# A three-part decoder layer on one core: wider stack loads, one reciprocal store a group, the end of the quantisation on ScalarE, and a later wait in the output product

## The chip, the cores and the metric

The kernel runs on one core of one Trainium2 chip. A core has TensorE (matmul, with its weight loads shown apart as PEld), VectorE (DVE), ScalarE (ACT), GpSimd (POOL) and SyncE (SP), which here only issues DMAs; 16 DMA engines move the data. The metric is the device time of one execution in microseconds (us). The kernel before took 1116.17 us, the median of 3 runs from 1114.91 to 1116.53.

## The reference

For 16 batches of 256 tokens by 256 channels three blocks follow each other, each with a residual sum and a layer norm behind it (no scale, no shift):

```
x = norm(x + self_attention(x))       # 16 heads of 16, causal; rotation of q and k by head index
x = norm(x + cross_attention(x, ctx)) # 16 heads of 64, causal, a linear bias by distance; ctx is 256x256 a batch
x = norm(x + quantised_linear(x))     # 256 -> 256
```

Attention is softmax(q k^T * scale + mask) v, then an output projection. The quantised linear layer does, for each token (row):

```
scale = max(max|x|, 1e-6) / 127
x_q   = clip(round(x / scale), -128, 127) as int8
out   = (x_q @ weight_q^T) * scale * weight_scale + bias
```

All inputs and the output are float32, except the int8 weights.

## The kernel before

**Stages.** The program is written out by hand, engine by engine, with semaphores between them. Each engine runs `body(i)` for i from -1 to 17, and each body has 32 steps t. In steps 0 to 15 the 16 heads of self-attention of batch i are worked on, in steps 16 to 31 the 16 heads of cross-attention of batch i-1. Beside them stand units of other work, by the table UNITS (L48): projections q, k, v for the next batch, the output product o2 of batch i-2 (steps 6 to 9), its quantised layer (xqT at 18, ffn at 21), and so on. There is no planner: the order is the order of the code.

**One head.** TensorE computes the scores (L1098 for self-attention, L1105 for cross-attention), VectorE masks them and takes the row maximum (L856), ScalarE takes the exponential and the row sums (L703), TensorE transposes the result (L1116), VectorE copies it to SBUF (`copy_turned`, L895), and TensorE multiplies it with the values for a group of heads (`times_v`, L1148).

**Self-attention's scores in bf16.** q and k are split into three bf16 parts each (high, middle, low), and six products of parts are summed in one matmul over 96 rows: the six slots of `q_st` and `k_st` hold 16 rows each, with the part order of Q_PARTS = (0, 0, 0, 1, 1, 2) and K_PARTS = (0, 1, 2, 0, 1, 0). The parts are written by ScalarE and GpSimd (`qk1`, `parts`), stored to DRAM by `store_parts` (L459), and read back into the slots by `load_stack` (L471), six DMAs of 16 partitions by 8 KB for q and six for k. The first scores of a batch (L1098, t=0) wait for all of them (L1090).

**Reciprocals of the row sums.** For a group (16 heads of self-attention, 4 of cross-attention) VectorE inverts the sums and transposes them (L872 to L879) into `recip_t`, SP stores them to DRAM (`store_recip`, L438, four DMAs of 32 or 8 partitions), waits until they have landed, and reads them back spread over partitions (`spread_recip`, L450, 8 or 2 DMAs). VectorE then multiplies the group's output with them (`divide_values`, L889, at the steps in DIVIDED: t=21 for self-attention, t=25, 29, 1 and 5 for the four groups of cross-attention). GpSimd splits the products of cross-attention into a high and a low half (L550, L552, steps in SPLIT_STEPS), and `y2_split` counts those halves, 8 a batch.

**The output product.** `o2_piece` (L1068 to L1083) runs as four pieces at t=6 to 9: a piece takes one half of the tokens and four of the eight channel chunks, three matmuls a chunk. Piece 0 waits for `y2_split` of the first two groups (chunks 0 to 3), piece 1 for all four groups (chunks 4 to 7).

**The quantisation.** On VectorE: row maxima and scales at t=14, `divide` at t=15 (L839, twice 128x256: times the inverse scale, plus the number ROUND = 1.5 x 2^23, which rounds), `quantise` at t=16 (L845: less ROUND, max with -128; L847: min with 127, written as bf16). GpSimd's sum L580 at t=17 waits for L839. TensorE transposes xq at t=18 (L1060).

**SP's order in a body.** All DMAs of the loop are issued by SP in this order: store of the last cross-attention group of the body before ("-4"), the loads of x_in, xT_raw and cT_raw, the spread of group -4, store and spread of the self-attention group (8), `store_parts` of q and k, store and spread of group 16, `load_stack` of q, store and spread of group 20, `load_stack` of k, the store of the output, store and spread of group 24. A wait in this list holds up everything behind it.

Of the kernel before, what the change touches and what calls it, by code (L numbers as in the profile page):

```python
# [23 lines left out]
P = 128  # L24
# [14 lines left out]

Q_PARTS = (0, 0, 0, 1, 1, 2)  # L40
K_PARTS = (0, 1, 2, 0, 1, 0)

# [156 lines left out]
def build(nc, x, xT_in, cT_in, w_attn, bqk, bqk_swapped, bv1, w_proj, b_proj, wq, bq, wk, bk, wv, bv, wo, bo,  # L199
# [11 lines left out]
    with ExitStack() as stack:  # L211
# [36 lines left out]

        rel_mask = sb("rel_mask", [P, T])
        minus_half = sb("minus_half", [P, QT])  # L250

# [124 lines left out]
        SETUP = SCALED + 2 + 4 + 2  # L376
        STACK_LOADS = 2 * SLOTS
        PARTS = 6
# [31 lines left out]
        def _(sp):  # L410
# [19 lines left out]
            def store_recip(i, first):  # L430

                if not head_of(i, first):
                    return
                o, k, heads = out_parity(first), kind_of(first), group_heads(first)
                sp.wait_ge(recip_turned, out_use(i, first)[0] + 1)
                rows = recip_dram[o].rearrange("h (q b r) -> b (h q) r", q=QT, r=32)
                for m in range(4):
                    sp.dma_start(rows[m, 0:2 * heads], recip_t[32 * m:32 * m + 2 * heads, o]).then_inc(recip_stored[k], 16)  # L438

            def spread_recip(i, first):  # L440

                if not head_of(i, first):
                    return
                o, k, heads = out_parity(first), kind_of(first), group_heads(first)
                sp.wait_ge(recip_stored[k], 64 * groups_done(i, first))
                wait(sp, y2_split, 2 * splits_done(i, first))
                rows = recip_dram[o].rearrange("(a e) t -> a (e t)", e=2)
                parts_of = P // (heads // 2)
                for m in range(heads // 2):
                    sp.dma_start(recip[m * parts_of:(m + 1) * parts_of, o], rows[m].partition_broadcast(parts_of)  # L450
                                 ).then_inc(recip_loaded[k and 1 + o], 16)

            def store_parts(i, n):
# [3 lines left out]
                if there(i):  # L457
                    wait_alone(sp, stacks_loaded, 16 * SLOTS * 2 * b)
                sp.dma_start(parts_dram[n].rearrange("l p c t -> p l (c t)"),  # L459
                             parts[:, n].rearrange("p l c t -> p l (c t)")).then_inc(parts_stored[n], 16)  # L460

            def load_stack(i, n):

                b = i + 1
                st, order = ((q_st, Q_PARTS), (k_st, K_PARTS))[n]
                wait_alone(sp, parts_stored[n], 16 * b + 16)

                if there(i):
                    sp.wait_ge(scores_ready, head_of(i, H - 1)[3] + 1)
                for s in range(SLOTS):  # L470
                    sp.dma_start(  # L471
                        st[s * D1:(s + 1) * D1].rearrange("d h t -> d (h t)"),
                        parts_dram[n, order[s]].rearrange("(d h) c t -> d (h c t)", d=D1),
                    ).then_inc(stacks_loaded, 16)

            def body(i):
                store_recip(i, -4)
                if there(i + 1) and there(i):

# [5 lines left out]
                if there(i):  # L485
                    if there(i - 1):
                        wait_alone(sp, cT_split, 2 * (i - 1) + 2)
                    sp.dma_start(cT_raw[:], tiles(cT_in[i])).then_inc(cT_loaded, 16)
                spread_recip(i, -4)
                store_recip(i, 8)  # L490
# [25 lines left out]
        def _(pool):  # L516
            pool.sem_inc(out_stored, 16)
            nc.gpsimd.memset(minus_half[:], -0.5)
            nc.gpsimd.memset(recip_h[:], 0.0)
            nc.gpsimd.memset(v1[:], 0.0).then_inc(setup_pool, 1)  # L520
# [105 lines left out]
        def _(act):  # L626
# [23 lines left out]
            def unit(i, what):  # L650
# [35 lines left out]
                elif what[0] in "qk":  # L686
# [7 lines left out]
                    done.then_inc(taken, 1)  # L694

            def body(i):
                for t in range(STEPS):
                    if head := head_of(i, t):
# [3 lines left out]
                        for q, (lo, hi) in enumerate(((0, P), (P, SC))):  # L702
                            done = nc.scalar.activation(probs[:, t % HEAD_SLOTS, lo:hi], masked[:, t % 2, lo:hi],  # L703
                                                        ACT.Exp, bias=neg_max[:, t % 2, q:q + 1], scale=-1.0,
                                                        accum_out=sums[:, kind - 1, h, q:q + 1])
                        done.then_inc(probs_ready, 1)
                    for what in units_at(i, t):
                        unit(i, what)
# [10 lines left out]
        def _(dve):  # L719
# [114 lines left out]
            def divide(b):  # L834
# [3 lines left out]
                for q in range(QT):  # L838
                    nc.vector.tensor_scalar(x_div[:, q], x2[:, q], x_inv[:, q:q + 1], ROUND, ALU.mult, ALU.add  # L839
                                            ).then_inc(xq_steps, 1)  # L840

            def quantise(b):

                dve.wait_ge(xq_steps, 4 * b + 2)
                nc.vector.tensor_scalar(x_div[:], x_div[:], ROUND, -128.0, ALU.subtract, ALU.max).then_inc(xq_steps, 1)  # L845
                dve.wait_ge(xq_steps, 4 * b + 3)
                nc.vector.tensor_scalar(xq[:], x_div[:], 127.0, None, ALU.min).then_inc(xq_steps, 1)  # L847

# [107 lines left out]
        def _(pe):  # L956
# [111 lines left out]
            def o2_piece(i, m):  # L1068
# [6 lines left out]
                if m == 1:  # L1075
                    pe.wait_ge(y2_split, 8 * (i - 2) + 8)
                steps = [(k, w, s) for k in range(half * chunks, (half + 1) * chunks) for w, s in PRODUCTS]
                for n, (k, w, s) in enumerate(steps):
                    done = nc.tensor.matmul(proj_bank[bank_n][:, q * C:(q + 1) * C],  # L1079
                                            y2T_hl[s][:, k, q * P:(q + 1) * P], wo_hl[w][:, k],  # L1080
# [156 lines left out]
```

## Time and profile before

| what | us |
|---|---|
| median of 3 runs | 1116.17 |
| profiled execution, its own time | 1122.2 |
| its span in the profile | 1120.2 |
| TensorE busy | 994.6 |
| VectorE busy | 839.3 |
| ScalarE busy | 707.2 |
| GpSimd busy | 377.7 |

The page counts the matmuls as busy time with modelled ends. Its chain of work that ended last is 57% TensorE, 13% DMA, 12% VectorE and 8% SP's issues. The granted TensorE clock of the whole execution was 0.976 of full speed. Times in the trace are counted from the span's start; an idle time in square brackets is that of the engine just before the instruction, with what ended it.

### The profile page before, as it was taken

To read this page: it belongs to the slowest core of one execution; us is meant where nothing else is said; L and a number is where in the kernel's file an instruction comes from. 1 tells how busy PE (TensorE), PEld (TensorE's weight loads), DVE (VectorE), ACT (ScalarE), POOL (GpSimd) and SP (SyncE) were. 2 spreads that over 40 slices of the span, in tenths; PEclk is the share of its full clock that TensorE was granted. 3 is DMA by queue.
4 is the path that set the end of the run, shared out by engine and by line. 5 is a ranking of instruction groups with operands and counts; after the bars stand their busy time and mean duration, and the time that the engine had idled before them with its cause. 6 is when DMAs were issued, how large, how long until landed. Compare 5 with 4: busy or idle time off the path is not lost.

```text
span 1120.2 us, 27514 instructions
## 1 busy us (share of the span) xinstructions
PE 994.6 (89%) x8728; PEld 827.2 (74%) x8728; DVE 839.3 (75%) x3363; ACT 707.2 (63%) x2608; POOL 377.7 (34%) x407
## 2 busy tenths in 40 slices
PE   3468989999999999999999999999999999999882
PEld 3356778787878778787877788787877878787752
DVE  2734677878787786978787797878788787878483
ACT  2636767676666767676676767676676767666350
POOL 2531333333242433434243433324243333322321
PEclk9689999999999999999999999999999999999996
DMA  8533241505133150515234150514234150511010
GB/s 271 101 67 58 67 96 40 131 5 123 50 78 95 52 121 9 128 38 112 61 77 96 40 133 8 120 48 103 71 75 98 33 124 10 123 31 40 20 44 15
DMA packets 63087, 84.27 MB, mean 75 GB/s; under 512 B 17632, under 2 KB 48480, under 8 KB 59872
## 3 DMA queue, kind: packets, MB, share of 16 engines
q1 hardware_dynamic: 62512, 82.51, 31.2%
q8 instruction: 71, 1.16, 0.4%
q14 instruction: 72, 0.59, 0.2%
q10 hardware_dynamic: 432, 0.01, 0.0%
HBM read 65.17 MB, written 17.30 MB: 74 GB/s over the span
## 4 chain that ended last, share of the span: by engine, by line
PE 57%; DMA 13%; DVE 12%; SPq 8%; issue 5%; POOL 3%; ACT 2%; DVEq 0%; POOLq 0%; ACTq 0%
PE proj_bank L991 14%; PE probsT_bank L1116 9%; PE proj_bank L999 8%; PE out_bank L1148 7%; PE proj_bank L1079 7%; PE score_bank L1105 6%; DMA recip_dram<-recip_t 5%; DMA recip<-recip_dram 5%; DVE masked L856 4%; PE proj_bank L1006 3%; DMA k_st<-parts_dram 3%; DVE probsT L895 3%; SPq L438 2%; PE score_bank L1098 2%; SPq L471 2%
## 5 line engine op out<-in xcount | busy, mean ns | idle before, releaser
L703 ACT ACTIVATE probs<-masked,neg_max 128x128 f32<-128x128 f32 (+1 forms) x1024 | 457.5, 451 | 273.9 <-DVE neg_max L856 271.5
L895 DVE COPY probsT<-probsT_bank 128x384 f32<-128x384 f32 x512 | 259.7, 548 | 55.4 <-PE probsT_bank L1116 54.5
L1116 PE MATMUL probsT_bank<-ident,probs 128*128 128x128 f32 x1536 | 218.5, 278 | 5.4 <-ACT probs L703 3.8
L703 ACT ACTIVATION_READ_ACCUMULATOR probs<-masked,neg_max 128x1 f32 x1024 | 196.9, 192 | 0.0
L856 DVE CUSTOM_DVE_ANT_0 masked<-score_bank,mask 128x128 f32<-128x128 f32 (+1 forms) x512 | 152.0, 353 | 59.2 <-PE score_bank L1098 58.1
L1116 PEld LDWEIGHTS probsT_bank<-ident,probs 128*128 128x128 f32 x1536 | 172.4, 141 | 31.1 <-issue 15.2
L856 DVE CUSTOM_DVE_ANT_0 masked<-score_bank,rel_mask 128x128 f32<-128x128 f32 (+1 forms) x512 | 152.1, 351 | 42.6 <-PE score_bank L1105 39.7
L1148 PE MATMUL out_bank<-probsT,v 128*32 128x256 f32 (+3 forms) x2048 | 146.8, 333 | 23.3 <-DVE probsT L895 23.3
L1148 PEld LDWEIGHTS out_bank<-probsT,v 128*32 128x32 f32 (+1 forms) x2048 | 92.6, 124 | 80.9 <-DVE probsT L895 31.5
L1105 PE MATMUL score_bank<-k,q 64*128 64x128 f32 (+1 forms) x1024 | 118.5, 350 | 2.2 <-DVE neg_max L856 2.0
L550 POOL CAST y2T_h<-recip 128x512 fp32r<-128x512 f32 x64 | 40.0, 625 | 211.6 <-DVE recip L889 211.6
L526 POOL TENSOR_SCALAR ln_v<-ln_mv 128x2 f32<-128x2 f32 x48 | 10.6, 221 | 277.3 <-DVE ln_mv L786 277.3
L1079 PE MATMUL proj_bank<-wo_h,y2T_h 128*128 128x256 f32 x256 | 78.5, 306 | 24.8 <-POOL y2T_l L552 24.8
L1105 PEld LDWEIGHTS score_bank<-k,q 64*128 64x128 f32 x1024 | 67.0, 186 | 28.8 <-issue 19.2
L1098 PE MATMUL score_bank<-k_st,q_st 96*128 96x128 bf16 (+1 forms) x512 | 65.5, 251 | 25.6 <-DMA k_st<-parts_dram 20.7
L856 DVE DVE_READ_ACCUMULATOR2_ANT neg_max<- 128x1 f32 x1024 | 84.0, 82 | 0.2
L552 POOL TENSOR_TENSOR y2T_l<-recip,y2T_h 128x512 fp32r<-128x512 f32 x64 | 81.8, 1277 | 5.1
L991 PE MATMUL proj_bank<-cT_h,wk_h 128*128 128x256 f32 x256 | 77.9, 304 | 1.0 <-ACT q L692 0.9
L991 PE MATMUL proj_bank<-x1T_h,wq_h 128*128 128x256 f32 x256 | 76.6, 299 | 2.1 <-DVE x1T_l L803 1.2
L1079 PE MATMUL proj_bank<-wo_h,y2T_l 128*128 128x256 f32 x256 | 73.1, 286 | 0.0
L1079 PE MATMUL proj_bank<-wo_l,y2T_h 128*128 128x256 f32 x256 | 73.0, 285 | 0.0
L692 ACT ACTIVATE q<-proj_bank,bq_c 128x256 f32<-128x256 f32 x128 | 53.3, 469 | 30.9 <-PE proj_bank L991 30.8
(118 smaller groups left out, 2170.8 us busy)
## 6 DMA issues: line engine op xcount, KB each, us to landing
recip<-recip_dram SPq DMA_DIRECT2D x128, 128.0 KB, 3.1
parts_dram<-parts SPq DMA_DIRECT2D x32, 384.0 KB, 3.2
q_st<-parts_dram SPq DMA_DIRECT2D x96, 128.0 KB, 4.5
k_st<-parts_dram SPq DMA_DIRECT2D x96, 128.0 KB, 4.3
xT_raw<-in_xT SPq DMA_DIRECT2D x16, 256.0 KB, 3.1
x_in<-in_x SPq DMA_DIRECT2D x16, 256.0 KB, 2.8
cT_raw<-in_cT SPq DMA_DIRECT2D x16, 256.0 KB, 4.3
recip<-recip_dram SPq DMA_DIRECT2D x128, 32.0 KB, 1.9
```

The costliest lines, as they stand in the source:

```text
L552: nc.gpsimd.tensor_tensor(y2T_hl[1][:, p:p + 2], y, y2T_hl[0][:, p:p + 2].bitcast(f32), ALU.subtract).then_inc(y2_split, 1)
L692: done = nc.scalar.activation(dst[:, p], pb[:, n * T:(n + 1) * T], ACT.Identity, bias=bias[:, p:p + 1])
L703: done = nc.scalar.activation(probs[:, t % HEAD_SLOTS, lo:hi], masked[:, t % 2, lo:hi], ACT.Exp, bias=neg_max[:, t % 2, q:q + 1], scale=-1 ...
L856: done = nc.vector.tensor_tensor_reduce(out=masked[:, t % 2, lo:hi], in0=score_bank[t % 2][:, lo:hi], in1=(mask1 if kind == 1 else rel_mas ...
L895: nc.vector.tensor_copy(probsT[:, copy_slot(t)], probsT_bank[t % 2][:, 0:SC]).then_inc(turned_copied, 1)
L991: done = nc.tensor.matmul(pb[:, n * T:(n + 1) * T], w_hl[w][:, k, col:col + P], src_hl[s][:, k], start=(m == 0), stop=(m == len(steps) - 1))
L999: done = nc.tensor.matmul(out_ap, src_hl[s][:, k, q * P:(q + 1) * P], w_hl[w][:, k, lo:hi], start=(m == 0), stop=(m == len(steps) - 1))
L1079: done = nc.tensor.matmul(proj_bank[bank_n][:, q * C:(q + 1) * C], y2T_hl[s][:, k, q * P:(q + 1) * P], wo_hl[w][:, k], start=(half == 0 an ...
L1098: done = nc.tensor.matmul(score_bank[e][:, lo:hi], q_st[:, h + e, q * P:(q + 1) * P], k_st[:, h + e, 0:hi - lo], start=True, stop=True)
L1105: done = nc.tensor.matmul(score_bank[e][:, lo:hi], q2[r:r + D2, h // 2, q * P:(q + 1) * P], k2[r:r + D2, h // 2, 0:hi - lo], start=True, s ...
L1116: done = nc.tensor.transpose(probsT_bank[t % 2][:, c * P:(c + 1) * P], probs[:, t % HEAD_SLOTS, c * P:(c + 1) * P], ident[:])
L1148: done = nc.tensor.matmul(ob[r:r + m, col + lo:col + T], v, probsT[:, copy_slot(t + g - h), plo:phi], start=opens and kt == 0, stop=closes ...
```

## The change

Five edits. (1) `load_stack` issues three DMAs a stack, of 48, 32 and 16 partitions, by PART_RUNS: for q the source is one part repeated 3, 2 and 1 times, for k the first 3, 2 and 1 parts. The count STACK_LOADS goes from 12 to 6. (2) `store_recip` issues one DMA of all 128 partitions of `recip_t` for every group, also where only four heads are new; its wait goes from 64 to 16 a group. (3) The spread of group -4 stands ahead of the loads of x_in, xT_raw and cT_raw. (4) The quantisation is reordered: L839 multiplies and takes the min with 127, L845 takes the max with -128 and adds ROUND, and ScalarE subtracts ROUND and writes bf16 (`take_integers`, in ScalarE's body at t=17, ahead of its units); L847 is gone. (5) Piece 1 of the output product waits for three groups at its start and for the fourth ahead of its seventh matmul.

```diff
-Q_PARTS = (0, 0, 0, 1, 1, 2)
-K_PARTS = (0, 1, 2, 0, 1, 0)
+PART_RUNS = ((0, 3, 0), (3, 2, 1), (5, 1, 2))
...
-        STACK_LOADS = 2 * SLOTS
+        STACK_LOADS = 2 * len(PART_RUNS)
...
-                rows = recip_dram[o].rearrange("h (q b r) -> b (h q) r", q=QT, r=32)
-                for m in range(4):
-                    sp.dma_start(rows[m, 0:2 * heads], recip_t[32 * m:32 * m + 2 * heads, o]).then_inc(recip_stored[k], 16)
+                sp.dma_start(recip_dram[o].rearrange("h (q b r) -> b (h q) r", q=QT, r=32), recip_t[:, o]
+                             ).then_inc(recip_stored[k], 16)
...
-                sp.wait_ge(recip_stored[k], 64 * groups_done(i, first))
+                sp.wait_ge(recip_stored[k], 16 * groups_done(i, first))
...
-                for s in range(SLOTS):
-                    sp.dma_start(
-                        st[s * D1:(s + 1) * D1].rearrange("d h t -> d (h t)"),
-                        parts_dram[n, order[s]].rearrange("(d h) c t -> d (h c t)", d=D1),
-                    ).then_inc(stacks_loaded, 16)
+                rows = parts_dram[n].rearrange("l (d h) c t -> l d (h c t)", d=D1)
+                for s, count, part in PART_RUNS:
+                    src = (rows[part].partition_broadcast(count) if n == 0 else rows[0:count])
+                    sp.dma_start(st[s * D1:(s + count) * D1].rearrange("p h t -> p (h t)"), src
+                                 ).then_inc(stacks_loaded, 16)
 
             def body(i):
                 store_recip(i, -4)
+                spread_recip(i, -4)
...
-                spread_recip(i, -4)
                 store_recip(i, 8)
...
+            def take_integers(b):
+
+                act.wait_ge(xq_steps, 4 * b + 3)
+                nc.scalar.activation(xq[:], x_div[:], ACT.Identity, bias=minus_round[:, 0:1]).then_inc(xq_steps, 1)
...
+                    if t == 17 and there(i - 2):
+                        take_integers(i - 2)
...
-                    nc.vector.tensor_scalar(x_div[:, q], x2[:, q], x_inv[:, q:q + 1], ROUND, ALU.mult, ALU.add
+                    nc.vector.tensor_scalar(x_div[:, q], x2[:, q], x_inv[:, q:q + 1], 127.0, ALU.mult, ALU.min
...
-                nc.vector.tensor_scalar(x_div[:], x_div[:], ROUND, -128.0, ALU.subtract, ALU.max).then_inc(xq_steps, 1)
-                dve.wait_ge(xq_steps, 4 * b + 3)
-                nc.vector.tensor_scalar(xq[:], x_div[:], 127.0, None, ALU.min).then_inc(xq_steps, 1)
+                nc.vector.tensor_scalar(x_div[:], x_div[:], -128.0, ROUND, ALU.max, ALU.add).then_inc(xq_steps, 1)
...
-                    pe.wait_ge(y2_split, 8 * (i - 2) + 8)
+                    pe.wait_ge(y2_split, 8 * (i - 2) + 6)
                 steps = [(k, w, s) for k in range(half * chunks, (half + 1) * chunks) for w, s in PRODUCTS]
                 for n, (k, w, s) in enumerate(steps):
+                    if m == 1 and n == len(steps) // 2:
+                        pe.wait_ge(y2_split, 8 * (i - 2) + 8)
```

## Rows read from the trace of the kernel before

**Rows 1.** The page, part 1: busy time, share of the span, instructions.

```profile
PE 994.6 (89%) x8728; PEld 827.2 (74%) x8728; DVE 839.3 (75%) x3363; ACT 707.2 (63%) x2608; POOL 377.7 (34%) x407
```

**Rows 2.** Stretches: length, busy time of five engines, granted clock, DMA share, GB/s.

```profile
547.58:612.18 64.60, 60.41 (x544) 50.54 (x544) 51.22 (x207) 43.39 (x163) 22.97 (x25) 1.00 0.33 75
```

**Rows 3.** Waits, whole span: who waited for whom, total us, times, longest.

```profile
DVE recip L889 <- DMA recip<-recip_dram: 28.7, 24, 4.8
...
PE proj_bank L1079 <- POOL y2T_l L552: 24.8, 16, 5.7
PE out_bank L1148 <- DVE probsT L895: 23.3, 22, 1.5
...
PE score_bank L1098 <- DMA k_st<-parts_dram: 20.7, 9, 12.3
```

**Rows 4.** Timeline, TensorE, piece 1 of the output product: start, length, [idle before].

```profile
547.58 0.39 PE L1079 MATMUL proj_bank<-wo_h,y2T_h 128*128 128x256 f32 x1 [1.50 <-POOL y2T_l L552]
...
548.95 0.28 PE L1079 MATMUL proj_bank<-wo_l,y2T_h 128*128 128x256 f32 x1
```

**Rows 5.** The quantisation's lines on VectorE: shortest, median, longest ns.

```profile
L845 DVE TENSOR_SCALAR y_out<-y_out x16: 384/432/557, 184.8 to 1108.6; 128x512 f32<-128x512 f32 x16
...
L847 DVE TENSOR_SCALAR xq<-y_out x16: 426/1375/1378, 185.2 to 1109.1; 128x512 bf16<-128x512 f32 x16
```

**Rows 6.** Timeline around L847 on three engines, and one late L847.

```profile
503.95 1.45 POOL L580 TENSOR_TENSOR x<-x,bf_b 128x512 f32<-128x512 f32 x1
...
504.30 1.38 DVE L847 TENSOR_SCALAR xq<-y_out 128x512 bf16<-128x512 f32 x1
...
506.67 1.51 PE L1148 MATMUL out_bank<-probsT,v 128*32 128x256 f32 x32 [1.41 <-DVE probsT L895]
...
1010.94 0.43 DVE L847 TENSOR_SCALAR xq<-y_out 128x512 bf16<-128x512 f32 x1
```

**Rows 7.** Timeline, ScalarE at t=16 to 18 of the same body.

```profile
504.42 0.67 ACT L714 CAST parts<-qk 128x512 bf16<-128x512 f32 x1
...
507.20 0.40 ACT L703 ACTIVATE probs<-masked,neg_max 128x128 f32<-128x128 f32 x1 [1.22 <-DVE neg_max L856]
```

**Rows 8.** Timeline of SP's issues over one body.

```profile
580.30 2.84 SPq L471 DMA_DIRECT2D q_st<-parts_dram  x6
585.20 1.28 SPq L438 DMA_DIRECT2D recip_dram<-recip_t  x4
588.97 2.06 SPq L450 DMA_DIRECT2D recip<-recip_dram  x2
591.13 2.85 SPq L471 DMA_DIRECT2D k_st<-parts_dram  x6
...
602.95 0.40 SPq L481 DMA_DIRECT2D x_in<-in_x  x1
...
603.90 0.46 SPq L488 DMA_DIRECT2D cT_raw<-in_cT  x1
```

**Rows 9.** DMA view, 1082.4 to 1084.5: only four stores of 8 rows.

```profile
DMA packets 64, 0.00 MB, mean 2 GB/s; under 512 B 64, under 2 KB 64, under 8 KB 64
```

**Rows 10.** DMA view, 1010.63 to 1013.3: only four stores of 32 rows.

```profile
q1 hardware_dynamic: 192, 0.02, 4.7%
```

**Rows 11.** Stretches, columns as in rows 2: parts stored, q_st loading, then behind it.

```profile
576.20:577.20 1.00, 1.00 (x11) 0.91 (x9) 0.71 (x3) 1.00 (x4) 0.71 (x2) 1.00 1.01 347
...
963.90:970.00 6.10, 6.10 (x55) 5.06 (x56) 5.61 (x25) 3.40 (x12) 1.36 (x4) 1.00 0.93 162
...
587.00:591.00 4.00, 4.00 (x36) 2.91 (x34) 3.80 (x14) 2.56 (x10) 3.14 (x5) 1.00 0.09 25
```

**Rows 12.** Timeline: the division before the body's end, the next body's first scores.

```profile
595.09 0.68 DVE L889 TENSOR_TENSOR recip<-out_bank,recip 128x512 f32<-128x512 f32 x1
...
599.29 0.49 PE L1098 MATMUL score_bank<-k_st,q_st 96*128 96x128 bf16 x4 [1.30 <-DMA k_st<-parts_dram]
```

**Rows 13.** The chain that ended last, near its end: start, us, what.

```profile
1096.56 6.51 PE proj_bank L1079 x36
```

More of the change, by code:

```diff
@@ L249, in build @@
         rel_mask = sb("rel_mask", [P, T])
+        minus_round = sb("minus_round", [P, 1])
         minus_half = sb("minus_half", [P, QT])
@@ L433, in store_recip @@
                     return
-                o, k, heads = out_parity(first), kind_of(first), group_heads(first)
+                o, k = out_parity(first), kind_of(first)
                 sp.wait_ge(recip_turned, out_use(i, first)[0] + 1)
-                rows = recip_dram[o].rearrange("h (q b r) -> b (h q) r", q=QT, r=32)
-                for m in range(4):
-                    sp.dma_start(rows[m, 0:2 * heads], recip_t[32 * m:32 * m + 2 * heads, o]).then_inc(recip_stored[k], 16)
+                sp.dma_start(recip_dram[o].rearrange("h (q b r) -> b (h q) r", q=QT, r=32), recip_t[:, o]
+                             ).then_inc(recip_stored[k], 16)
             def spread_recip(i, first):
@@ L457, in store_parts @@
                 if there(i):
-                    wait_alone(sp, stacks_loaded, 16 * SLOTS * 2 * b)
+                    wait_alone(sp, stacks_loaded, 16 * STACK_LOADS * b)
                 sp.dma_start(parts_dram[n].rearrange("l p c t -> p l (c t)"),
@@ L464, in load_stack @@
                 b = i + 1
-                st, order = ((q_st, Q_PARTS), (k_st, K_PARTS))[n]
+                st = (q_st, k_st)[n]
                 wait_alone(sp, parts_stored[n], 16 * b + 16)
@@ L518, in _ @@
             nc.gpsimd.memset(minus_half[:], -0.5)
+            nc.gpsimd.memset(minus_round[:], -ROUND)
             nc.gpsimd.memset(recip_h[:], 0.0)
```

## The prediction, made before the changed kernel was run

> **What bounds the kernel now.** The page's head first: the span is 1120.2 us, TensorE is busy 89% of it, VectorE 75%, ScalarE 63% [rows 1]. Then stretches of one batch period each, cut where the output product's second piece begins, 13 of them, one shown: they last 62.7 to 65.0 us, TensorE busy 60.1 to 60.5 of them at the full granted clock, 2.4 GHz [rows 2]. So about 3.3 us a period is there to be won and no more. The waits view names what ends TensorE's idle time [rows 3]. Three recur:
> - the output product on GpSimd's split: 24.8 us, 16 times, the last of them 5.7, so 19.1 over 15 periods;
> - the value product on VectorE's copies (L895): 23.3 us, 22 times; 13 are one wait of 1.40 to 1.52 a period, 18.5 us together;
> - the first scores on k_st: 20.7 us, 9 times, 12.3 at the start, so 8.4 over the 14 full periods that load stacks.
>
> **Output product (L1076).** In the period at 547.58 TensorE had been idle 1.50 us when the split let it go [rows 4]. The new wait lets the six matmuls through that need only chunks 4 and 5; the twelve run from 547.58 to 549.2, so six hide about 0.75. Seven of the 15 waits are 1.00 to 1.04, where VectorE's own copies set the time of L889; in the longer ones L889 waited for its spread (28.7 us in 24 waits, over all groups [rows 3]), which SP issues behind three input loads, 0.40 to 0.46 us each [rows 8]. The moved spread passes them. Nothing is lost by the move: the three loads go some 2 us later, and their readers are 17 steps or more away (t=22, 24, 27). What remains is 0.25 to 0.35 a period: 19.1 less 15 x 0.3 gives 14.5 saved. Bounds: 11 (the matmuls alone) and 19.
>
> **Quantisation.** L847 takes 0.43 us at the fastest and 1.375 at the median, L845 0.43 [rows 5]. At 504.30 L847 starts inside GpSimd's L580 and ends as L580 has ended; at 1010.94, where L580 had run earlier, it takes 0.43 [rows 6]. TensorE waits 1.41 us right behind it. Without L847 the copies come 1.38 earlier: 13 waits, 18.5 us, leave 0.05 each, 17.8 saved. ScalarE's added operation is new; the nearest row is the 128x512 cast L714, 0.67 us. It falls in the 1.22 us that ScalarE idles behind the exponentials of t=17 [rows 7]: done about 506.6, needed by the transposes of xq behind the value product, about 506.8. It costs nothing; without that cover at most 0.7 a period. Queued behind its wait are exp(18) and the copy of xqT, with a step of slack. The danger is L845: it now starts within 0.2 us of L580's start, and if L580 comes first it takes 1.37 and the saving falls to 0.4 a period (12 us in all). Both orders are driven by the same steps as now, so I keep 17.8, with 5 as the lower bound.
>
> **Stores of reciprocals.** Four issues, 1.28 us for a small group [rows 8], become one of about 0.45 (a 128-partition transfer, x_in, takes 0.40 [rows 8]), so 0.8 us of SP time goes. But 128 pieces of 128 bytes are sent instead of 32, and their target is now written with an outermost count of 4. The packet counts matter here. Four stores of 8 rows make 64 packets, 16 a store; four of 32 rows make 192, 48 a store [rows 9, 10]. That is 8 + 8 and 32 + 16: rows, plus one completion for each DMA engine that took part. I read it so: a transfer runs on as many engines, up to 16, as divide its outermost count. A store on 4 engines then sends 32 pieces through each; 192 packets keep the engines 4.7% of 2.67 us x 16 busy, 0.01 us a packet, so 0.3 us more, 2 at most. Against the saved issues: nothing either way, within 1 us a group.
>
> **Stack loads.** Bytes are the same. Six issues take 2.84 us [rows 8] and three about 1.4. That alone brings little, since the engines are the limit: in 963.9 to 970 they are 93% busy at 162 GB/s [rows 11].
> Now by the count. The k source of three parts is one contiguous block (a part is exactly 16 rows of 4,096 elements), so it can go as 48 rows on 16 engines. The q source is not: it is a copy dimension of step zero, 3 or 2, in front of the 16 rows. By my reading of [rows 9, 10] it runs on 3 and then 2 engines. The first engine takes 16 rows, 16 rows and 1: 33 rows of 8 KB, where each engine now takes 6.
> The Trainium skill says this outright (DMA: Bandwidth & Descriptors, "Rules for kernel authors"): a leading zero-stride broadcast of c copies confines the whole DMA to at most c engines. By that rule this edit is a loss, whatever the issue time saves. No row of before has an outermost count below 8, so the trace agrees only down to 8.
> Price of a row on one engine. Fast end: 347 GB/s at 1.01 busy, 22 GB/s an engine, 0.37 us [rows 11], so 12.3 us for 33. Slow end: 5.7 busy us for 64 KB an engine in 963.9 to 970, 0.71 us a row, 23.4 us. I take 14: the few engines do not share the same 16 partitions with 15 others, so it is nearer the fast end.
> What hangs on it [rows 8, 11, 12]: q_st is issued at 580.30, and I let its data move from 581.3; by 587 to 591 the engines are only 9% busy, so it was through at about 587, and the reciprocals' store queued behind it let SP go on at 588.97, 2.0 later. After: first engine free at 595.3, store landed 597.3 (the store uses that engine too), spread 1.1 us of issues, k_st issued at 598.4. It now lands 8.0 us after its first issue (591.13 to 599.15); with 48 rows I take 7, so 605.4. TensorE was ready at 597.99 and will be at 596.7 with the quantisation's 1.3 us. It waits 8.7 instead of 0.6 on average (8.4/14): 8.1 x 14 = 113 us. L889 at 595.09 waits too, some 7 us, but k_st ends last, so that is inside.
>
> **Ends.** Start: q_st lands about 8 us later on its first engine, k_st behind it 3 later: +3. End [rows 13]: the six early matmuls 1.1 and ScalarE's 0.67 for L847's 1.37, -2.
>
> **Sum.** Against the profiled execution's 1122.2 us (span 1120.2): -14.5 - 17.8 + 113 + 3 - 2 = 1204. That execution lies 6.0 above the median of the runs, 1116.17, so 1198.
>
> **Rivals.**
> - *All loads keep 16 engines* (the transfer is cut by its 48 target rows). For: all counts seen are multiples of 8, so a confining count has not been seen. Against: the completions follow the count. The chain from q_st to k_st then shortens by 1 to 2 us, 6 of the 8.4 go, and 3 at the start: 1122.2 - 32.3 - 6 - 3 - 2 - 6 = 1073. This one is faster. It decides as soon as the first engine clears q_st in less than about 8 us, for then the loss is under the 32 us gained.
> - *The k loads are confined too* (their source keeps its part dimension of 3 and 2). k_st lands at 598.4 + 0.9 + 0.6 + 14 + 1.3 = 615.2, 9.8 later, 14 times, and 9 more at the start: 1344. For: q and k are written in one form. Against: only k's dimensions merge.
> - *A row stays at 0.71 us on a lone engine*: 9.4 us more x 14, 1330. At 0.37 us: 1174.
> - *L845 runs into L580*: +12 on any of these (13 periods at 0.95).
>
> **Chances.** Forecast (q confined, 14 us) 0.50 with its own range 1150 to 1270; slow rows 0.15; both confined 0.16; not confined 0.17; the rest within no change 0.02. The 1198 is the likeliest case, no mean. The range of 8 in 10 has to take in both signs, 1068 to 1335. About 0.2%, 2.2 us, is what can be told from no change: faster 0.17, same 0.02, slower 0.81.
>
> **What would show it.** In the page after: DMA share in the stack slices far below 9 while q_st takes 15 us to land; packets in a q load with 3, 2 and 16 completions (51, 34, 32 packets) against 64 for k's first; "PE score_bank L1098 <- DMA k_st" near 120 us; the wait of L1079 on L552 near 10 us (15 x 0.3 and the last one less 1.1), that of L1148 near 5; L845 at 0.43 and no L847. The prediction is wrong if q_st lands within 6 us of its issue, or if the periods are shorter than 63 us.

## The result, and the profile after

The changed kernel takes 1239.1 us (median, 1237.3 to 1241.52) where the kernel before takes 1116.35 in the same rounds: 1.109 times as long, 95% interval 1.1047 to 1.1133. Slower was forecast, 1198 us, and the time lies in the range given; the loss was put at 82 us and is 123.

The page of the changed kernel, head and part 1 (columns as in [rows 1]):

```profile
span 1239.7 us, 27179 instructions
...
PE 1028.8 (83%) x8728; PEld 860.9 (69%) x8728; DVE 834.9 (67%) x3347; ACT 719.8 (58%) x2624; POOL 364.6 (29%) x408
```

TensorE does the same 8728 matmuls, yet its busy time has grown by 34.2 us, from 994.6. Its idle time has grown by 85.3, from 125.6 to 210.9. The waits of the changed kernel (columns as in [rows 3]; L1105 answers to L1098, L1086 to L1079, L1155 to L1148, L894 to L889) say where:

```profile
PE score_bank L1105 <- DMA k_st<-parts_dram: 130.7, 16, 17.1
...
DVE recip L894 <- DMA recip<-recip_dram: 86.1, 16, 8.5
...
PE out_bank L1155 <- DVE probsT L900: 17.8, 22, 1.1
...
PE proj_bank L1086 <- POOL y2T_l L552: 8.9, 16, 3.6
```

The wait for k_st is up by 110.0, that for GpSimd's split down by 15.9, that for VectorE's copies down by 5.5.

SP's timeline over the same part of a body as [rows 8]:

```profile
646.19 1.98 SPq L472 DMA_DIRECT2D q_st<-parts_dram  x3
651.72 0.56 SPq L436 DMA_DIRECT2D recip_dram<-recip_t  x1
663.35 1.13 SPq L449 DMA_DIRECT2D recip<-recip_dram  x2
664.58 1.46 SPq L472 DMA_DIRECT2D k_st<-parts_dram  x3
```

The issues are shorter, as the change means them to be. But the spread (L449) can go only when the store of 651.72 has landed, and that is at 663.35, 17.2 us after q's first issue and 11.6 behind its own; in [rows 8] it is 3.8 behind. The stretches of that body (length, busy times, granted clock, DMA share, GB/s) show why, and what follows:

```profile
600.28:671.85 71.57, 62.89 (x544) 53.15 (x545) 50.86 (x206) 44.18 (x163) 22.76 (x25) 0.93 0.25 68
600.28:606.00 5.72, 5.72 (x32) 5.66 (x33) 3.13 (x13) 2.70 (x10) 0.00 (x0) 0.59 0.17 57
606.00:612.00 6.00, 6.00 (x60) 5.28 (x59) 4.27 (x21) 4.36 (x17) 1.89 (x2) 1.00 0.54 168
...
651.50:661.00 9.50, 9.50 (x74) 7.39 (x73) 8.98 (x35) 6.64 (x25) 5.03 (x7) 1.00 0.17 52
...
664.58:671.85 7.27, 0.00 (x0) 0.03 (x1) 3.33 (x12) 1.86 (x8) 1.89 (x2) 0.63 0.86 183
```

From 651.5 to 661 the 16 DMA engines are 17% busy: 2.7 engines' worth, and they work off q's load. Its first data move at 647.8 and its last row has landed at 662.5, by the single packets of the trace. In [rows 11] the same load held all 16 at 93% for 6 us. Then k_st is loaded at 86%, on all engines, in 7 us, while TensorE does not run one matmul. The granted clock falls to 0.63 in that gap. And the 5.72 us behind the gap before that one, which ends at 600.28, run at 0.59 of 2.4 GHz: 32 matmuls. Behind the 14 gaps of the full periods it is 0.52 to 0.62. The same place of the kernel before, without the gap:

```profile
599.29:605.00 5.71, 5.71 (x55) 5.03 (x56) 3.63 (x16) 3.43 (x12) 0.32 (x1) 1.00 0.28 83
```

55 matmuls in the same time. A period of 71.57 us holds 62.89 busy us for the 544 matmuls that took 60.41 in [rows 2]: 2.5 more, 14 times, is 35, the whole growth of 34.2.

The packets tell on how many engines the loads ran. The DMA view of the 17.2 us from q's first issue to the spread, and that of the same stretch in the kernel of the experiments that has q's six old loads (e2_wide_k, 620.20 to 627.73):

```profile
DMA packets 410, 1.08 MB, mean 63 GB/s; under 512 B 185, under 2 KB 185, under 8 KB 313
...
DMA packets 486, 1.09 MB, mean 145 GB/s; under 512 B 260, under 2 KB 260, under 8 KB 388
```

Of the 185 small packets 128 are the store's rows; the others have 4 bytes, one for each engine that took part in a transfer, as the prediction read [rows 9, 10]. By their times 32 end the two loads of the spread before and 4 the store, and 21 are left for q's three loads: 3 + 2 + 16. Six loads on 16 engines leave 96, and 260 is 75 more than 185. The store's rows go in four lots of 32, at 653.0, 657.0, 659.5 and 662.5: the last of its 4 engines gets to them when the first engine of q's load is through.

The quantisation, VectorE's remaining operation (shortest, median, longest ns), then the timeline around it, which answers to [rows 5] and [rows 6]:

```profile
L852 DVE TENSOR_SCALAR y_out<-y_out x16: 388/1486/1500, 204.1 to 1228.8; 128x512 f32<-128x512 f32 x16
...
633.94 1.27 POOL L580 TENSOR_TENSOR x<-x,bf_b 128x512 f32<-128x512 f32 x1
634.01 1.49 DVE L852 TENSOR_SCALAR y_out<-y_out 128x512 f32<-128x512 f32 x1
635.92 0.71 ACT L699 ACTIVATE xq<-y_out,minus_round 128x512 bf16<-128x512 f32 x1
636.48 1.51 PE L1155 MATMUL out_bank<-probsT,v 128*32 128x256 f32 x32 [1.04 <-DVE probsT L900]
```

L847 is gone, but L852 starts 0.07 us behind GpSimd's L580 and takes 1.49: it ends 0.3 us after L580. In 13 of the 16 batches it is so. TensorE waits 1.04 us a period where it waited 1.41.

### The profile page after: what moved, and what is told of

It reads as the page before. It is cut to its first block, busy times and chain, and to the rows that moved or that the text cites. A ratio compares the mean times of both kernels' runs of the same rounds, so it can differ in the third digit from the quotient of the medians.

```text
span 1239.7 us, 27179 instructions
## 1 busy us (share of the span) xinstructions
PE 1028.8 (83%) x8728; PEld 860.9 (69%) x8728; DVE 834.9 (67%) x3347; ACT 719.8 (58%) x2624; POOL 364.6 (29%) x408
## 4 chain that ended last, share of the span: by engine, by line
PE 50%; DMA 25%; DVE 11%; issue 6%; SPq 3%; POOL 3%; ACT 2%; DVEq 0%; POOLq 0%
PE proj_bank L996 16%; DMA recip_dram<-recip_t 14%; DMA k_st<-parts_dram 10%; PE probsT_bank L1123 9%; PE out_bank L1155 7%; PE proj_bank L1086 5%; DVE masked L861 4%; PE proj_bank L1004 4%; PE score_bank L1112 3%; PE score_bank L1105 3%; DVE probsT L900 2%; POOL y2T_l L552 2%; PE proj_bank L1011 2%; SPq L449 2%; SPq L472 2%
## 5 line engine op out<-in xcount | busy, mean ns | idle before, releaser
L1123 PE MATMUL probsT_bank<-ident,probs 128*128 128x128 f32 x1536 | 227.1, 285 | 5.5 <-ACT probs L708 3.9
L1123 PEld LDWEIGHTS probsT_bank<-ident,probs 128*128 128x128 f32 x1536 | 180.0, 145 | 31.2 <-issue 15.2
L1105 PE MATMUL score_bank<-k_st,q_st 96*128 96x128 bf16 (+1 forms) x512 | 69.7, 263 | 133.4 <-DMA k_st<-parts_dram 130.7
L1155 PE MATMUL out_bank<-probsT,v 128*32 128x256 f32 (+3 forms) x2048 | 147.9, 336 | 17.8 <-DVE probsT L900 17.8
L1155 PEld LDWEIGHTS out_bank<-probsT,v 128*32 128x32 f32 (+1 forms) x2048 | 93.0, 125 | 76.2 <-DVE probsT L900 26.1
L1105 PEld LDWEIGHTS score_bank<-k_st,q_st 96*128 96x128 bf16 x512 | 39.0, 102 | 144.9 <-issue 133.9
L894 DVE TENSOR_TENSOR recip<-out_bank,recip 128x512 f32<-128x512 f32 x64 | 43.7, 683 | 86.3 <-DMA recip<-recip_dram 86.1
L996 PE MATMUL proj_bank<-x1T_h,wq_h 128*128 128x256 f32 x256 | 89.1, 348 | 0.9 <-ACT q L692 0.9
L526 POOL TENSOR_SCALAR ln_v<-ln_mv 128x2 f32<-128x2 f32 x48 | 10.6, 221 | 263.0 <-DVE ln_mv L793 263.0
L1086 PE MATMUL proj_bank<-wo_h,y2T_h 128*128 128x256 f32 x256 | 79.8, 312 | 8.9 <-POOL y2T_l L552 8.9
L996 PE MATMUL proj_bank<-x1T_l,wq_h 128*128 128x256 f32 x256 | 81.2, 317 | 0.0
```

What stands on the lines that cost most here:

```text
L996: done = nc.tensor.matmul(pb[:, n * T:(n + 1) * T], w_hl[w][:, k, col:col + P], src_hl[s][:, k], start=(m == 0), stop=(m == len(steps) - 1))
L1105: done = nc.tensor.matmul(score_bank[e][:, lo:hi], q_st[:, h + e, q * P:(q + 1) * P], k_st[:, h + e, 0:hi - lo], start=True, stop=True)
L1123: done = nc.tensor.transpose(probsT_bank[t % 2][:, c * P:(c + 1) * P], probs[:, t % HEAD_SLOTS, c * P:(c + 1) * P], ident[:])
L1155: done = nc.tensor.matmul(ob[r:r + m, col + lo:col + T], v, probsT[:, copy_slot(t + g - h), plo:phi], start=opens and kt == 0, stop=closes ...
```

## The experiments

The kernel before ran in each of the three sets: 1120.74 us in the first, 1120.66 in the second, 1118.55 in the third. Ratios are against it.

### Which part costs: the loads undone, and the loads alone

The changed kernel with the twelve old loads of 16 partitions:

```
-  for s, count, part in PART_RUNS: ... st[s*D1:(s+count)*D1] ...
+  for s in range(SLOTS): ... st[s*D1:(s+1)*D1] <- parts_dram[n, order[s]]
```

> The changed kernel with the stack loads as before: 12 DMAs of 16 partitions; the four other edits stay. Theory (all of the loss lies in the stack loads): the first scores wait for k_st no longer than before, 8.4 us in the periods together instead of 7.3 each, the granted clock is back at full, and the time is under before: 1116 - 14 (output product) - 5 to 18 (quantisation) = 1085 to 1097 us. If L852 runs into GpSimd's sum here too (1.49 us), 1093 to 1097; if it doesn't, 1080 to 1085. Rival (the reciprocals' store on four engines or the moved spread cost as well): 1116 or more.

Measured: 1089.33 us, 0.9718 (0.9671 to 0.9765), granted clock 0.982 instead of 0.926. The wait for k_st is 13.9 us, 12.9 of it at the start. So everything but the loads makes the kernel 31 us faster, and the loads cost 150 on top of that (1239.1 less 1089.3; the runs are of two sets).

The kernel before with nothing changed but the loads:

> The kernel before with the wide stack loads alone. Theory: the waits of 7.3 us a period for k_st and the slower clock behind them come from this edit alone: 1239 plus what the other edits gave, 1250 to 1265 us. Rival (the loss needs the store of 128 pieces on four engines behind the loads, which then waits for the busiest engines): stores of 8 rows, on engines that include the first three, wait just as long by the theory; by the rival the time stays under 1200.

Measured: 1259.11 us, 1.123 (1.1164 to 1.1296). Its wait for k_st:

```profile
PE score_bank L1097 <- DMA k_st<-parts_dram: 139.0, 16, 17.8
```

Alone the loads cost 138 us. On top of them the other parts give 20 by the medians and 16 by the ratios and the profiled spans (1255.6 to 1239.7), not 31. It is not that the time they save is waited away at k_st: that wait is 8.3 us shorter with them. TensorE's idle time falls by 26.8 us, from 237.7 to 210.9, but its busy time grows by 10.9, from 1017.9 to 1028.8. A period of this kernel holds 61.8 to 63.1 busy us, 62.3 in the mean of 13, where the changed one has 63.0. The granted clock behind its gaps is 0.50 to 0.71, though its gaps are no shorter. Why the slow stretch is longer in the changed kernel is not shown.

### Which load, and why: q, k, and k with gaps

The changed kernel with q's six old loads and the new k loads of 48, 32 and 16:

```
+  for s, count, part in (PART_RUNS if n else [(s, 1, part) for s, part in enumerate(Q_PARTS)]):
+      src = rows[0:count] if n else rows[part]
```

> The changed kernel with q's loads as before (six of 16 partitions) and k's wide (48, 32, 16). Theory (a DMA runs on as many engines as divide its outermost count; k's source merges to 48 rows): k costs nothing, 0 to 8 us below e1_old_stacks, since three issues replace six and the rest of the wait for k_st goes. Rival (wide loads are slow as such, by their 384 KB, or k's as well as q's): k_st lands later and the time is 1150 us or more.

Measured: 1085.08 us, 0.9689 (0.9634 to 0.9745): 4 us below the twelve old loads of the same set, with intervals that overlap. SP's timeline of it, and the row of its page with k's load of 48 rows (KB each, us from issue to landing):

```profile
620.20 4.07 SPq L474 DMA_DIRECT2D q_st<-parts_dram  x6
625.74 0.58 SPq L438 DMA_DIRECT2D recip_dram<-recip_t  x1
627.73 1.11 SPq L451 DMA_DIRECT2D recip<-recip_dram  x2
628.96 1.43 SPq L474 DMA_DIRECT2D k_st<-parts_dram  x3
...
k_st<-parts_dram SPq DMA_DIRECT2D x16, 384.0 KB, 5.2
```

The store lands 2.0 us behind its issue, and the wide k load is harmless: q's loads alone did it. Two readings were left of why: the parts that are read several times, or the small count in front. So the same kernel with 16 rows of gap between two parts in DRAM. k's source then reads every byte once, but its counts of 3 and 2 cannot be joined with the 16 rows behind them:

```
-  parts_dram = nc.dram_tensor("parts_dram", (2, 3, P, KC, T), ...).ap()
+  parts_dram = nc.dram_tensor("parts_dram", (2, 3, P + D1, KC, T), ...).ap()[:, :, 0:P]
```

> As e2_wide_k, but the three parts lie 16 rows apart in DRAM, so k's source can't merge to 48 rows and keeps outermost counts of 3 and 2; it repeats nothing. Bytes, issues and rows are the same. Theory (the outermost count confines it): k_st lands 14 to 15 us after its issue instead of 7, the wait for it is 8 to 9 us a period, and the time is 1235 to 1270 us. Rival (the repeated source, step zero, is what made q slow): the time is that of e2_wide_k.

Measured: 1240.74 us, 1.1071 (1.1013 to 1.1129). Its waits and SP's timeline:

```profile
PE score_bank L1107 <- DMA k_st<-parts_dram: 134.5, 16, 19.6
...
659.56 1.97 SPq L474 DMA_DIRECT2D k_st<-parts_dram  x3
...
664.46 0.57 SPq L438 DMA_DIRECT2D recip_dram<-recip_t  x1
676.58 1.14 SPq L451 DMA_DIRECT2D recip<-recip_dram  x2
```

The spread behind k's load goes 17.0 us after that load's first issue, as it does 17.2 behind q's in the changed kernel. 156 us come from a gap in DRAM and nothing else. It is the count in front, not the repetition.

### The three other parts, each alone on the kernel before

ScalarE ends the quantisation:

```
-  nc.vector.tensor_scalar(x_div, x_div, ROUND, -128.0, subtract, max); wait
-  nc.vector.tensor_scalar(xq, x_div, 127.0, None, min)
+  nc.vector.tensor_scalar(x_div, x_div, -128.0, ROUND, max, add)
+  (ScalarE, t == 17)  nc.scalar.activation(xq, x_div, Identity, bias=minus_round)
```

> The kernel before with one part of the change: ScalarE ends the quantisation; loads, stores and waits of the output product as before. Theory (VectorE's remaining operation still starts some 0.1 us behind GpSimd's L580 and is blocked by it for 1.4 to 1.5 us, as in the changed kernel, so that only 0.3 to 0.5 us a period is won): 4 to 8 us faster than before; the remaining operation has a mean near 1.3 us; TensorE's wait of the value product on VectorE's copies is 1.0 to 1.1 a period, near 16 to 18 us in all instead of 23.3. Rival 1 (the collision comes only with the other parts, which shift the steps): the operation takes 0.43, the wait falls to about 5 us and the kernel is 16 to 18 us faster, as the prediction had it. Rival 2 (ScalarE's added 0.71 us is not hidden): no gain or up to 5 us slower, with new idle time of TensorE on ScalarE's exponentials.

Measured: 1122.57 us, 1.0016 (0.9988 to 1.0044). The remaining operation, and two waits (those of [rows 3] were 28.7 and 23.3):

```profile
L854 DVE TENSOR_SCALAR y_out<-y_out x16: 385/1487/1490, 181.1 to 1104.1; 128x512 f32<-128x512 f32 x16
...
DVE recip L896 <- DMA recip<-recip_dram: 30.8, 22, 4.9
...
PE out_bank L1155 <- DVE probsT L902: 18.3, 23, 1.0
```

The collision is there without any other part. TensorE's wait is 5 us shorter, yet no time is won, where 4 to 8 us were expected: a miss in the time, though not in the mechanism: the operation and the wait came as expected. Why no time is won is not shown. The profiled execution is the fastest of the twelve and its span is 5.2 us below that of before (idle 9.7 less, busy 4.5 more), so its rows can't tell; VectorE's wait for the spread is 2.1 us longer in them, which would fit a VectorE that is let go earlier and then waits.

The spread four units earlier, and the wait half way:

```
-  pe.wait_ge(y2_split, 8 * (i - 2) + 8)
+  pe.wait_ge(y2_split, 8 * (i - 2) + 6)
+      if m == 1 and n == len(steps) // 2: pe.wait_ge(y2_split, 8 * (i - 2) + 8)
```

> The kernel before with one part of the change: the spread of the reciprocals is issued four units earlier and the output product waits for the last two chunks half way; all else as before. Theory (the term of the prediction stands by itself): the wait of TensorE on GpSimd's split falls from 24.8 to 8 to 10 us and the kernel is 13 to 16 us faster. Rival (the idle time moves to the next wait, the value product on VectorE's copies or the scores on k_st): the split's wait falls as much but another grows by half of it or more, and the kernel is less than 8 us faster.

Measured: 1105.74 us, 0.9861 (0.9821 to 0.9901), 11 to 20 us faster. Its wait, a little above the 8 to 10 expected:

```profile
PE proj_bank L1081 <- POOL y2T_l L552: 11.8, 17, 5.2
```

The two edits of this part, the earlier spread and the later wait, were not tried apart.

One store a group:

```
-  for m in range(4): sp.dma_start(rows[m, 0:2 * heads], recip_t[32*m:32*m + 2*heads, o])
+  sp.dma_start(recip_dram[o].rearrange("h (q b r) -> b (h q) r", ...), recip_t[:, o])
```

> The kernel before with one part of the change: one store of 128 rows a group of reciprocals instead of four small ones, on the 4 engines that its outermost count allows. Theory: neither way, within 3 us of before; SP's issue time falls by 0.8 us a group, and the time from the store's issue to the landing stays within 0.5 us of before. Rival 1 (SP's time counts, since k_st is issued behind the store and the spread): k_st's wait falls from 20.7 by 5 us or more, and the kernel is 5 to 8 us faster. Rival 2 (the wait for 4 engines instead of 16 costs): the spread lands 0.5 to 2 us later, VectorE's wait for it grows from 28.7 by 7 us or more, and the kernel is 3 us or more slower.

Measured: 1099.47 us, 0.982 (0.9787 to 0.9853): 16 to 24 us faster, where both the prediction and the expectation said nothing. Its waits, SP's timeline around the k load, and the DMA view from 557.78 to 559.76, where one store is alone:

```profile
PE score_bank L1097 <- DMA k_st<-parts_dram: 14.7, 3, 11.2
...
DVE recip L888 <- DMA recip<-recip_dram: 10.1, 9, 3.5
...
513.11 0.58 SPq L436 DMA_DIRECT2D recip_dram<-recip_t  x1
515.83 1.10 SPq L449 DMA_DIRECT2D recip<-recip_dram  x2
517.02 2.84 SPq L470 DMA_DIRECT2D k_st<-parts_dram  x6
...
521.82 0.57 SPq L436 DMA_DIRECT2D recip_dram<-recip_t  x1
524.71 1.10 SPq L449 DMA_DIRECT2D recip<-recip_dram  x2
...
DMA packets 132, 0.02 MB, mean 8 GB/s; under 512 B 132, under 2 KB 132, under 8 KB 132
```

132 packets are the 128 rows and one for each of 4 engines. From the first store issue to the first issue of its spread the mean over the 80 groups is 2.42 us, against 3.45 before. Where the queue is quiet little of that is won, 2.18 become 1.97; behind other transfers a microsecond and more. In the same body of before the store behind q's load (521.90) takes 4.07 and the one behind k's (530.61) 4.68; above they are 2.72 (513.11) and 2.89 (521.82). VectorE's wait for the spread falls from 28.7 to 10.1 us. TensorE's idle time falls by 13.6 us, from 125.6 to 112.0, 6.0 of it at k_st and 4.6 at GpSimd's split; the other 6.3 us of the span are busy time, and what makes that shorter is not shown. Twelve periods from the third on, cut at one of VectorE's divisions, had lengths from 62.7 to 65.1 us; now eleven of them are 62.5 to 62.8. The three single ratios multiply (0.9861 x 0.982 x 1.0016) to 0.970, and the three parts together gave 0.9718: without the new loads the parts do not get in each other's way, as far as the intervals tell.

### The collision taken away

The kernel with q's old loads and wide k loads, and GpSimd's L580 waiting one step longer:

```
-  pool.wait_ge(xq_steps, 4 * b + 2)
+  pool.wait_ge(xq_steps, 4 * b + 3)
```

> The changed kernel with q's loads as before (six of 16 rows), k's loads of 48, 32 and 16, and GpSimd's sum L580 waiting until VectorE's remaining operation of the quantisation is through (its wait count is one higher). Theory (the two lie on one another by a start order that is off by 0.1 us, whichever comes first blocks the other): the VectorE operation falls from a mean near 1.3 us to 0.43 to 0.5, TensorE's wait of the value product behind it from about 1.0 to 0.1 a period, and the kernel is 10 to 13 us faster than the same without the added wait, which stood at 0.9689 of before: about 0.958, 1073 us. Rival (the later sum delays what GpSimd does next, or VectorE's next operations run into it instead): the operation falls to 0.43 but the next ones grow by as much, and the kernel stays within 4 us of 0.969, or is slower.

Measured: 1075.04 us, 0.9604 (0.9571 to 0.9636). It ran again in the third set as the reference for the others:

> The kernel with wide k loads and GpSimd's later sum once more, on the same chip as the two that differ from it in one thing each. Both theories of those runs expect of it what it gave before, 0.957 to 0.964 of the kernel before, about 1073 to 1078 us.

Measured: 1073.66 us, 0.9606 (0.9569 to 0.9642). The timeline of the first of the two where the operations lay on one another, and a stretch of one period:

```profile
602.21 0.38 DVE L854 TENSOR_SCALAR y_out<-y_out 128x512 f32<-128x512 f32 x1
...
602.67 1.28 POOL L582 TENSOR_TENSOR x<-x,bf_b 128x512 f32<-128x512 f32 x1 [0.49 <-DVE y_out L854]
...
603.58 1.51 PE L1157 MATMUL out_bank<-probsT,v 128*32 128x256 f32 x32
...
570.00:630.90 60.90, 60.58 (x545) 51.17 (x546) 49.76 (x207) 43.90 (x164) 22.66 (x26) 1.00 0.33 81
```

VectorE's operation takes 0.38, TensorE's wait behind it is gone, and a period is 60.90 us with 60.58 busy. Against the same kernel without the longer wait the span falls from 1082.6 to 1073.4 and 1073.2, 9 us, and the ratio from 0.9689 to 0.9604, 9.5 us: just under the 10 to 13 expected.

The same edit on the changed kernel:

> The changed kernel with nothing but GpSimd's sum L580 waiting until VectorE's remaining operation of the quantisation is through. Theory (the blocked operation lies inside the loop from k_st's landing to the next q load, so its time counts even where the loads set the period): L852 falls from a mean near 1.4 us to about 0.4, TensorE's wait on VectorE's copies from 17.8 to 2 to 5 us, and the kernel is 10 to 14 us faster than the changed one: ratio 1.096 to 1.101 of before. Rival (the chain of loads sets the period, and an earlier VectorE only makes TensorE wait longer for k_st): L1155's wait falls as much, the wait for k_st grows from 130.7 to 140 us or more, and the ratio stays at 1.106 to 1.112.

Measured: 1233.2 us, 1.1022 (1.0977 to 1.1067). Its waits:

```profile
PE score_bank L1105 <- DMA k_st<-parts_dram: 140.3, 16, 18.4
...
PE out_bank L1155 <- DVE probsT L900: 4.4, 9, 0.9
```

Each theory holds in one half: the wait on the copies is within the 2 to 5 of the first, that for k_st is the 140 of the rival, and the ratio lies between the two. The wait on the copies is 13.4 us shorter, that for k_st 9.6 longer; the span is 8.1 shorter, and of that 4.3 is a shorter busy time of TensorE. The intervals of the two ratios still touch. So the collision is worth some 6 to 8 us in the changed kernel, somewhat less than the 9 to 10 where the loads do not hold TensorE.

### The store's worth with the other parts there

The later-sum kernel with four small stores again:

> The kernel with wide k loads and GpSimd's later sum (0.9604 of before), with one thing undone: four small stores a group of reciprocals instead of one of 128 rows. The kernel before with the single store alone stood at 0.982, where the prediction had priced it at nothing. Theory (what the single store takes away is the time from VectorE's reciprocals to the landed spread, 1.2 us or more a group, on which VectorE's L889 and behind it TensorE wait; with TensorE 60.6 us busy of a 60.9 us period nearly all of that is still uncovered): 8 to 20 us slower than with one store, ratio 0.967 to 0.979; VectorE's wait for the spread and TensorE's for GpSimd's split grow; periods of 61.5 to 62.5 us, no longer equal to each other. Rival (the earlier spread and the fewer k issues have already taken what the store gave): within 3 us of one store, 0.958 to 0.963.

Measured: 1094.66 us, 0.9793 (0.9754 to 0.9833), 21 us above the same with one store in the same set, just past the 8 to 20 expected. Its waits:

```profile
PE score_bank L1108 <- DMA k_st<-parts_dram: 22.7, 13, 10.1
...
DVE recip L897 <- DMA recip<-recip_dram: 26.8, 18, 4.9
```

With one store they are 13.6 and 10.6. The store is worth 20 us alone and 21 with all else in place; here too some 13 us of it are idle time of TensorE and 6.3 busy time (999.1 against 992.8).

### Fewer q loads without the small count

The later-sum kernel, with q's copies made when the parts are stored, in six slots in DRAM, and one load of 96 rows:

```
+  for s, count, part in PART_RUNS:
+      src = parts[:, 0, part].rearrange("p c t -> p (c t)").unsqueeze(1).to_broadcast([P, count, KC * T])
+      sp.dma_start(parts_dram[0, s:s + count].rearrange("l p c t -> p l (c t)"), src)
...
-  six loads of q_st
+  one: st[0:96] <- the six slots
```

> The kernel with wide k loads and GpSimd's later sum, and q's stack put together when the parts are stored: three stores write 3, 2 and 1 copies of q's parts into six slots in DRAM, which lie one behind the other, and one load of 96 rows reads them. 384 KB more are written a batch, and SP issues 4 transfers for q instead of 7. Theory (only the repeated dimension in front confines a load; a block of 96 rows that lie one behind the other runs on all 16 engines): q_st lands 5 to 7 us after its issue, not 17, TensorE does not wait for k_st, and the kernel is within 4 us of 0.9604 of before. Rival (a wide target of 96 partitions, or the store of repeated parts, is confined all the same): q_st or the store takes 14 us or more, the wait for k_st is back at 5 us or more a period, and the kernel is slower than before.

Measured: 1071.75 us, 0.9579 (0.9542 to 0.9615), the fastest of all, though its interval does not part it from 0.9606. SP's timeline, and the row of its page with q's load:

```profile
614.57 0.52 SPq L480 DMA_DIRECT2D q_st<-parts_dram  x1
618.93 0.56 SPq L438 DMA_DIRECT2D recip_dram<-recip_t  x1
620.90 1.10 SPq L451 DMA_DIRECT2D recip<-recip_dram  x2
...
q_st<-parts_dram SPq DMA_DIRECT2D x16, 768.0 KB, 6.0
```

768 KB land in 6.0 us with a single issue. The store in this kernel repeats a part too, but behind 128 partitions, and its median from issue to landing is 2.9 to 3.1 us. What the change meant to do with q can be had; only the copies must not stand in front.

## Why the prediction was right in sign and short by a third

**The loads, right.** q on 3 and then 2 engines, 33 rows on the first: the store was to land 17.0 us after q's first issue and lands 17.2 after it (the load itself is slower than said, 1.6 us to the first data and 14.7 for the rows where 1.0 and 14 were taken, and the store quicker behind it, 0.9 where 2.0 was taken, so that the near hit is in part luck); k on 16 engines was to land 7 us behind its issue and takes 7.3 (664.58 to 671.85). The undone loads, the loads alone and the gap in DRAM show that the count in front is the cause. The rule that the prediction quoted from the Trainium skill (DMA: Bandwidth & Descriptors, "Rules for kernel authors") agrees with all of them. The 17% share and the 21 end packets leave no room for the rival that all loads keep 16 engines, the 7.3 us none for the rival that k is confined too. The wait for k_st was put at 116 us more and is 110.0 more: 14 periods at 7.5 instead of 8.7, because TensorE itself is ready later; and at the ends 10 us more than said, since the wait at 103.26, 8.3 us, in front of the first full period, was left out.

**The missing 38 us.** Against the profiled execution the sum gave 81.8 us more; measured are 119.5 of span. By the two traces: TensorE's busy time +34.2, where the sum had nothing; the copies' wait 12.3 more than said; k_st -6, and the other waits together -3. The runs split it so: the loads alone cost 138 where 116 was said, and the other parts give 16 to 20 on top of them where 34 was said (14.5 + 17.8 + 2).

**The step that failed: a wait was priced at its length.** The prediction took 8.1 x 14 and nothing for the matmuls behind each wait. The first 5.72 us of them run at a granted clock of 0.59, 2.5 us a period. A gap of 7.3 us costs 9.8. (In the kernel with the loads alone the slow stretch is less, 1.9 a period.) No full period of before has such a gap, but its start has: these scores, behind a wait of 12.33 us, take 0.80 us where the same four matmuls take 0.49 at 599.29 [rows 12], and the clock granted from 45.21 to 50.93 is 0.50. This row of the kernel before could have set a bound:

```profile
45.21 0.80 PE L1098 MATMUL score_bank<-k_st,q_st 96*128 96x128 bf16 x4 [12.33 <-DMA k_st<-parts_dram]
```

**Quantisation: the rival came true, and there was less behind it.** "L845 runs into L580", given as a danger at +12, is what happens in 13 periods. The prediction kept 17.8 since "both orders are driven by the same steps as now"; yet L845's start is set by L839's end and L580's by the same event, and 0.07 us decides. In the kernel before L845 led L580 by 0.12, by this line and [rows 6]; why the order turned is not shown.

```profile
503.83 0.43 DVE L845 TENSOR_SCALAR y_out<-y_out 128x512 f32<-128x512 f32 x1
```

The kernel with the later sum shows the collision is the cause. The part alone gave nothing, however, neither 17.8 nor its lower bound 5 (at most 1.3 us by the interval); that VectorE then waits for the spread is a reading that no run tests. ScalarE's operation takes 0.71 where 0.67 was taken and stays hidden, as said.

**Output product, right.** 14.5 forecast, 11 to 20 measured alone; the wait falls from 24.8 to 8.9 in the changed kernel where 10 was said, and to 11.8 alone. Of the 15 waits, six and not seven are 1.00 to 1.04; nothing hangs on it.

**Stores, wrong, and hidden in the result.** "Nothing either way, within 1 us a group" is worth 20 us. The saving per group, 0.8 us of issues, was about right (1.0 of the way to the spread). What it hangs on was not looked up: [rows 3] has VectorE waiting 24 times, 28.7 us, for just this chain, and the prediction used that row for the output product alone. The cost of the 4 engines that it weighed against the saving does not take it away. That the three parts together gave 31 us without the new loads, where 14.5 + 17.8 + 2 had been summed, is luck: 17.8 too much and 20 too little.

## What to carry to other kernels

Before small loads are joined into one, look at the count in front of source and target: here 3 and 2 in front ran on 3 and 2 engines, 16, 48 and 96 on all 16. Put copies behind the partitions, or make them in DRAM once. Price a new wait of TensorE at its length plus the slow stretch behind it, here 1.9 to 2.5 us for waits of 7 to 9. Before a saving of a microsecond on a queue is put at nothing, look in the waits for an engine whose idle time ends on that queue. And before a shorter wait is counted in full, try it alone: here 5 us less of TensorE's wait on the copies gave no time.

## What the runs showed of the hardware

- 33 rows of 8 KB on one DMA engine took 14.7 us in the changed kernel (647.8 to 662.5), 0.45 us a row; the last of them, which moved alone, followed each other at 0.31. The next small store on the queue waited for them, 11.6 us from issue to the spread, against 2.0 behind loads on all 16 engines.
- In 7.3 us without a matmul (664.58 to 671.85) the granted clock is 0.63, and behind another such gap 0.59 in the next 5.72 us: a mean of the two levels (1.2 and 2.4 GHz), nearer the lower. It is 1.00 in the 6 us after that.
- A 128x512 tensor_scalar of VectorE takes 0.38 us alone and 1.49 when it starts 0.06 or 0.07 behind a GpSimd tensor_tensor of 1.27. The Trainium skill (SBUF — State Buffer, "Who interferes with whom") says that when VectorE works in a mode that uses both port pairs, the one to issue first gets the pair shared with GpSimd for its whole instruction and the other is blocked. The runs agree as to who waits, 1.49 against 0.38; which mode VectorE was in no trace shows. The margin that decided was 0.06 or 0.07 us.
- Where the queue was quiet, a store of 128 rows of 128 bytes on 4 engines let its spread go 1.97 us after its issue; four stores of a small group needed 2.18 from the first issue.
